# Gated feed-forward kernel: the first cond load halved over two queues, and a narrower first cond matmul

## What was changed

The load of cond and of the k = 0 norm weights (64 rows, 36 KB) is issued as two loads of 32 rows, one at the head of SyncE's queue and one at the head of ScalarE's, each with its own semaphore. The first x columns move from ScalarE's queue to the second place of SyncE's. The k = 1 up weights of the first block move from ScalarE's queue to SyncE's fifth place. The first cond matmul streams 16 columns (the batches) instead of 128; the second still streams 128. The warm-ups ahead of the first cond matmul go from five of 512 columns and one of 128 to four of 512; those behind it from one of 512 and two of 128 to one of 512 and one of 128.

```diff
--- before.py
+++ after.py
@@ -32,7 +32,7 @@
 
 FP16_BIAS = 1536.0
 ROUND_FP16 = ROUND + 0x6600
-WARM_LONG, WARM_SHORT, WARM_LAST = 5, 1, 2
+WARM_LONG, WARM_LAST = 4, 1
 RSQRT_SEED = float(0x5F3759DF)
 RSQRT_STEPS = 3
 
@@ -66,6 +66,7 @@
         up_sb = sb("up_sb", [P, UP_BLOCKS, K, BLOCK], F32)
         down_sb = sb("down_sb", [P, FCH, D], F32)
         cond_norm_sb = sb("cond_norm_sb", [C, batches + D], F32)
+        COND_ROWS = [slice(0, C // 2), slice(C // 2, C)]
         COND_FIRST = [slice(0, batches + P), slice(batches + P, batches + D)]
         norm_sb = cond_norm_sb[:, batches:batches + D].rearrange("c (k p) -> c k p", k=K)
 
@@ -136,7 +137,8 @@
                    3: xt_sb[:, :, :, :].rearrange("p o k t -> p (o k t)")[:, (bodies - 2) * K * body_tokens:]}
 
 
-        cond_loaded = [sem(f"cond_loaded{k}") for k in range(K)]
+        cond_loaded = sem("cond_loaded")
+        cond_rows_loaded = [sem(f"cond_rows_loaded{n}") for n in range(len(COND_ROWS))]
         up_first_loaded = [sem(f"up_first_loaded{n}") for n in range(len(FIRST_PIECES))]
         up_loaded = [sem(f"up_loaded{n}") for n in range(1, UP_BLOCKS)]
         down_loaded = sem("down_loaded")
@@ -330,9 +332,12 @@
-            sp.dma_start(cond_norm_sb[:, COND_FIRST[0]], cond_norm_t[:, COND_FIRST[0]]).then_inc(cond_loaded[0], 16)
-            sp.dma_start(cond_norm_sb[:, COND_FIRST[1]], cond_norm_t[:, COND_FIRST[1]]).then_inc(cond_loaded[1], 16)
+            sp.dma_start(cond_norm_sb[COND_ROWS[0], COND_FIRST[0]], cond_norm_t[COND_ROWS[0], COND_FIRST[0]])\
+                .then_inc(cond_rows_loaded[0], 16)
+            sp.dma_start(xt_sb[:, 0, 0, 0:TOK], x_cols[0, :, 0, 0:TOK]).then_inc(xt_first_loaded[0], 16)
+            sp.dma_start(cond_norm_sb[:, COND_FIRST[1]], cond_norm_t[:, COND_FIRST[1]]).then_inc(cond_loaded, 16)
             sp.dma_start(xt_sb[:, 0, 0, TOK:body_tokens], x_cols[0, :, 0, TOK:body_tokens]).then_inc(xt_first_loaded[1], 16)
+            sp.dma_start(up_sb[:, 0, 1, :], up_t[:, 0, 1, :]).then_inc(up_first_loaded[EXTRA + 1], 16)
             sp.dma_start(xt_sb[:, 0, 1, :], x_cols[0, :, 1, :]).then_inc(xt_loaded, 16)
             sp.dma_start(up_sb[:, 1, :, :], up_t[:, 1, :, :]).then_inc(up_loaded[0], 16)
             sp.dma_start(x_sb[:, 0:ROWS, :, :], x_rows[0:ROWS].rearrange("b p j d -> p b j d")).then_inc(x_loaded, 16)
@@ -419,8 +424,13 @@
 
             def scale_product(k):
 
-                pe.wait_ge(cond_loaded[k], 16)
-                nc.tensor.matmul(scale_ps[k][:, 0:P], norm_sb[:, k, :], cond_norm_sb[:, 0:P],
+                if k == 0:
+                    for rows_loaded in cond_rows_loaded:
+                        pe.wait_ge(rows_loaded, 16)
+                else:
+                    pe.wait_ge(cond_loaded, 16)
+                columns = batches if k == 0 else P
+                nc.tensor.matmul(scale_ps[k][:, 0:columns], norm_sb[:, k, :], cond_norm_sb[:, 0:columns],
                                  start=False, stop=True).then_inc(scale_ps_ready, 1)
 
             def first_body():
@@ -564,7 +574,6 @@
                 nc.tensor.matmul(scale_ps[k][:, 0:P], unit[:, :], unit[:, :], start=True, stop=False)
             pe.wait_ge(warm_ready, 1)
             warm_up(WARM_LONG, BLOCK)
-            warm_up(WARM_SHORT, P)
             scale_product(0)
             warm_up(1, BLOCK)
             warm_up(WARM_LAST, P)
@@ -699,8 +708,9 @@
                     if j == 2 and not last:
                         next_squares(i)
 
-            act.dma_start(xt_sb[:, 0, 0, 0:TOK], x_cols[0, :, 0, 0:TOK]).then_inc(xt_first_loaded[0], 16)
-            for n, (k, columns) in enumerate(FIRST_PIECES):
+            act.dma_start(cond_norm_sb[COND_ROWS[1], COND_FIRST[0]], cond_norm_t[COND_ROWS[1], COND_FIRST[0]])\
+                .then_inc(cond_rows_loaded[1], 16)
+            for n, (k, columns) in enumerate(FIRST_PIECES[:EXTRA + 1]):
                 act.dma_start(up_sb[:, 0, k, columns], up_t[:, 0, k, columns]).then_inc(up_first_loaded[n], 16)
             act.wait_ge(bias_ready, 1)
             nc.scalar.activation(gelu[:, 0, 0:1], round_bias[:, :], ACT.Gelu)
```

## The program it belongs to

```python
# x (16, 256, 256), cond (16, 64), norm_w (256, 64), up_w (2048, 256), down_w (256, 1024), all float32
scale = cond @ norm_w.T + 1.0
ms = mean(x * x, axis=-1, keepdims=True)
h = x * (scale[:, None, :] * rsqrt(ms + EPS))
u = h @ up_w.T
val, gate = split(u, 2, axis=-1)
h = val * gelu(gate)
hq = round(h * 127 / rowmax|h|) / (127 / rowmax|h|)      # one scale for each row
wq = clip(round(down_w / mean|down_w|), -1, 1) * mean|down_w|
y = hq @ wq.T + x
```

## The kernel as it stood

| | before |
|---|---|
| time, median of 3 | 215.47 us |
| time of the profiled execution | 215.43 us |
| its span | 213.6 us |
| TensorE matmul busy | 209.8 us (98%) |
| VectorE busy | 178.4 us (83%) |
| ScalarE busy | 143.4 us (67%) |
| share of TensorE in the chain that ended last | 98% |
| DMA share of the 16 engines from 3 to 14 us | 0.73 to 1.08 |

### One profiled run, no edit

The page is one execution under the profiler, slowest core; times in us unless marked ns, Lnnn a source line. Parts: engine busy times, 40 slices in busy tenths (PEclk is TensorE's granted clock), DMA queues, the critical chain, the costliest instruction groups (busy, mean ns, idle before and its releaser), DMA issues.

```text
span 213.6 us, 4160 instructions
## 1 busy us (share of the span) xinstructions
PE 209.8 (98%) x1069; PEld 172.0 (81%) x1069; DVE 178.4 (83%) x392; ACT 143.4 (67%) x204; POOL 24.4 (11%) x122
## 2 busy tenths in 40 slices
PE   8999999999999999999999999999999999999994
PEld 3888888788888888888888788888888888878884
DVE  1699999999898939979598877979689795998884
ACT  4369899998657947369476694567753696745631
POOL 1000331002300140001300032000410004000000
PEclk9999999999999999999999999999999999999999
DMA  5992004965496542963449533785229654254565
GB/s 138 364 412 83 2 0 97 287 150 111 98 289 154 152 98 67 253 156 117 98 153 210 141 122 63 252 190 147 62 60 274 151 139 92 69 85 133 175 109 179
DMA packets 75069, 31.69 MB, mean 148 GB/s; under 512 B 64560, under 2 KB 65712, under 8 KB 74928
## 3 DMA queue, kind: packets, MB, share of 16 engines
q1 hardware_dynamic: 74480, 30.88, 54.0%
q10 hardware_dynamic: 576, 0.66, 1.1%
HBM read 19.47 MB, written 12.06 MB: 148 GB/s over the span
## 4 chain that ended last, share of the span: by engine, by line
PE 98%; DVE 0%; issue 0%; POOL 0%; POOLq 0%
PE gate_ps L486 34%; PE val_ps L486 34%; PE y_ps L513 8%; PE gate_ps L431 3%; PE y_ps L431 3%; PE val_ps L431 3%; PE setup_ps L513 2%; PE spare_ps L513 2%; PE setup_ps L486 2%; PE y_ps L418 1%; PE setup_ps L431 1%; PE spare_ps L486 1%; PE spare_ps L431 1%; PE val_ps L599 0%; PE val_ps L584 0%; PE spare_ps L423 0%
## 5 line engine op out<-in xcount | busy, mean ns | idle before, releaser
L617 ACT ACTIVATE gelu<-gate_ps,rs 128x512 f32<-128x512 f32 x58 | 38.8, 676 | 33.4 <-PE gate_ps L486 29.8
L819 DVE TENSOR_TENSOR h<-val_ps,gelu 128x512 f32<-128x512 f32 x57 | 38.8, 680 | 18.1 <-PE val_ps L486 13.3
L626 ACT ACTIVATE h_round<-h,round_bias,quant 128x1024 f32<-128x1024 f32 x28 | 34.9, 1245 | 20.1 <-DVE quant L872 20.0
L486 PE MATMUL val_ps<-up_hi,xs_hi 128*128 128x512 f32 (+1 forms) x108 | 42.7, 395 | 0.0
L486 PE MATMUL gate_ps<-up_hi,xs_hi 128*128 128x512 f32 x108 | 42.0, 389 | 0.0
L486 PE MATMUL gate_ps<-up_hi,xs_lo 128*128 128x512 f32 x108 | 42.0, 389 | 0.0
L486 PE MATMUL gate_ps<-up_lo,xs_hi 128*128 128x512 f32 x108 | 42.0, 389 | 0.0
L486 PE MATMUL val_ps<-up_hi,xs_lo 128*128 128x512 f32 (+1 forms) x108 | 41.9, 388 | 0.0
L486 PE MATMUL val_ps<-up_lo,xs_hi 128*128 128x512 f32 (+1 forms) x108 | 41.9, 388 | 0.0
L636 ACT ACTIVATE h_int<-h_round 128x1024 bf16<-128x1024 f32 x30 | 41.0, 1366 | 0.9
L886 DVE STREAM_TRANSPOSE h_blocks<-h_int 128x512 int32<-128x512 int32 x30 | 33.4, 1112 | 1.3 <-ACT h_int L636 0.9
(11 more groups left out here) (148 smaller groups left out, 251.5 us busy)
## 6 DMA issues: line engine op xcount, KB each, us to landing
block_rows<-h_blocks SPq DMA_DIRECT2D x30, 256.0 KB, 2.2
h_q<-block_rows SPq DMA_DIRECT2D x120, 64.0 KB, 2.6
x_sb<-x_rows SPq DMA_DIRECT2D x8, 512.0 KB, 3.6
xt_sb<-x_cols SPq DMA_DIRECT2D x7, 512.0 KB, 4.6
y_rows<-x_sb SPq DMA_DIRECT2D x14, 256.0 KB, 2.4
up_sb<-up_t SPq DMA_DIRECT2D x3, 512.0 KB, 8.2
down_sb<-down_t SPq DMA_DIRECT2D x1, 1024.0 KB, 11.1
y_rows<-x_sb SPq DMA_DIRECT2D x4, 128.0 KB, 1.8
```

Source lines behind the costliest of these rows:

```text
L486: mm = nc.tensor.matmul(out[:, 0:columns.stop - columns.start], x_part, up_part[:, n, k, columns], start=(m == 0), stop=(m == len(every) - 1))
L617: nc.scalar.activation(gelu[:, gelu_slot(i, j, c), :], pair(i, j, c)[0][:, :], ACT.Gelu, scale=rs[:, j:j + 1]).then_inc(gelu_ready, 1)
L626: nc.scalar.activation(h_round[:, slot, :], h_of(i, j)[:, 0:FF], ACT.Identity, scale=quant[:, j:j + 1], bias=bias[:, :])\
L819: nc.vector.tensor_tensor(rows[:, columns], pair(i, j, c)[1][:, :], gelu[:, gelu_slot(i, j, c), :], ALU.mult)\
```

## Forecast, written ahead of the run

TensorE was taken to bound the kernel throughout. Load 0.2, narrow matmul 0.2 and one warm-up 0.1 us made 0.5 us at the head, about half counting at the lower clock: 215.2 us, range 214.6 to 215.9.

## On the chip

New time over old: 1.0063, so slower.

| | before | after |
|---|---|---|
| time, median of 6 runs each, same chip | 215.04 us (214.76 to 215.56) | 216.56 us (216.30 to 217.36) |
| ratio, 95% interval | | 1.0063 (1.0049 to 1.0078) |
| time of the profiled execution | 215.43 us | 217.36 us |
| its span | 213.6 us | 215.6 us |
| first gate matmul starts | 5.28 us | 5.82 us |

By the ratio the loss is 1.35 us (1.05 to 1.68); the two medians as they stand are 1.52 us apart. Of the twelve executions so timed, eleven took longer than the slowest of the 55 of the kernel before in this document (216.00 us). The first profiled execution of the changed kernel is the longest of its six; a second profile, of an execution of 216.54 us, is shown beside it.

The account below looks back on a forecast made before the run.

Parts of the forecast that it names:

- the assumption that the clock would rise when it did: TensorE's head: with the clock rising as before, about half of the 0.5 us counts, 0.25 to 0.3 us.
- the landing time of the first data: Before the first gate matmul: x columns land near 3.8, 2.4 us after issue; split weights no later than 4.54.
- The halved load: Ahead of the first cond product: cond's load there about 0.2 us sooner, at about 3.5 instead of 3.73.
- Streaming 16 columns: First cond product: 16 columns instead of 128 leave mainly two weight loads, saving some 0.2 of 0.72 us.
- the likeliest case: Whole kernel: clock rises as before, 215.2 us, 0.27 us less; chance of a time within 0.2% was 0.47.
- The later loads: Behind the head: later loads keep their order in bytes, and TensorE has slack for them; no size given.
- The way to the other side: TensorE's head: fewer warm-ups and a gap at 3.2 to 3.5 delay the clock about 2 us, costing 1 us: 216.4.

Follow-up runs that it names:

- TensorE's part alone: Kernel before with a 16-column first cond matmul and the fewer warm-ups, every load as before: 216.45 against 215.54 us, ratio 1.0043.
- the loads alone: Kernel before with only the changed loads, TensorE's matmuls and warm-ups as before: 217.24 against 215.54 us, ratio 1.0080.

## Review

### Why the prediction was wrong

The change halved cond's first load over the heads of both queues, put the first x columns second on SyncE's queue and the k = 1 weights fifth, made the first cond matmul 16 columns wide and took 512 + 128 columns of warm-ups ahead of it and 128 behind it. The prediction was 215.2 us (214.6 to 215.9), a small gain; measured were 216.56 us against 215.04 us, 1.35 us slower by the ratio (1.05 to 1.68), and 1.55 us slower when timed again.

The main cause is that TensorE's clock rises late, so that the first real matmuls run at 1.2 GHz. In two profiled executions of the changed kernel the clock rose at about 10.8 and 9.3 us, against 6.9 in the one of the kernel before. In the shorter of the two, 0.89 of the 1.37 us by which the head was behind was the same work at the lower clock, and in the longer 1.53 of 2.08; the rest, 0.48 and 0.54 us, was the later start.

The step that failed first is the assumption that the clock would rise when it did. The second is the landing time of the first data. With the first data in time the real work did start at 4.78 to 4.87 us, where 4.8 was forecast, and the kernel was still 0.73 to 0.93 us slower.

Step by step:

- The halved load was to be there 0.2 us sooner, at 3.5, as the load was read as what let the cond product go at 3.73. That reading was wrong. The whole load was there at about 3.5 (2.7 us after its issue at 0.74), the halves at about 2.5, and the product waited for the warm-ups: with the halved loads and all warm-ups kept it still started at 3.73. In the changed kernel it started at 3.19, when four warm-ups had ended. With the same four and cond whole it started at 3.51. So the term came out at 0.54 us instead of 0.2, and it needed both the shorter warm-ups and the halves.
- Streaming 16 columns was to save 0.2 us: right. The product took 0.54 instead of 0.72 us when this alone was changed, and the kernel then took 215.05 against 215.34 us (ratio 0.9980 to 1.0005), which is no clear gain.
- The x columns were to land near 3.8, and the split weights to come no later: wrong. The x columns were in use at 5.15 and the weights at 5.26, and TensorE idled 1.37 us. The 2.4 us from issue to landing had been read where the x columns were the head of a queue; as second behind a small load, issued at 1.20, they took 3.8. The weights were second on their queue before and after, and took 4.0 instead of 2.6. From 1.5 to 2.5 us 0.05 MB moved instead of 0.12. With cond whole and the x columns first on ScalarE's queue again both were in use by 4.21.
- The clock was to rise when it did: the assumption of the likeliest case, and wrong. With only the narrow matmul and the fewer warm-ups, and every load as before, the real work started 0.41 us sooner and the kernel was 0.93 us slower (0.45 to 1.40), the clock low until about 9.3. With three long warm-ups and the short one taken out and nothing else, it was 0.73 us slower (0.39 to 1.10). With all warm-ups kept and only the narrow matmul, it was not slower. So the missing warm-ups make this part of the loss. The Trainium skill, in "TensorE: Matmul & The Clock Gate", section "What's actually happening", says that the default state is throttled and that activity releases it. The runs agree in direction: less warm-up work made the kernel slower in both, and in the profile of the first the rise came 2.4 us later. The profile of the second is its fastest execution and rose at about 7.4, so it does not show a late clock.
- The later loads were to keep their order in bytes, with slack for them on TensorE: wrong too, though hidden in the changed kernel. With the changed loads, all warm-ups and two more, the clock was up by 5.65 and the kernel was still 0.86 us slower (0.54 to 1.18): VectorE got the x columns of k = 1 at 9.06 instead of 8.20, TensorE waited 0.42 us for them, and the seven matmuls behind took 0.66 us longer than before, as split operands came late.
- The way to the other side was named with its size: fewer warm-ups and a small gap at 3.2 to 3.5 make the clock rise about 2 us late, 1 us, 216.4 us. The late rise and its size came true, by 2.4 and 3.9 us in the two profiles. The gap did not: TensorE went from the warm-ups into the cond product without a pause, and paused for 1.3 to 1.4 us ahead of the gate matmuls. A gap of 0.34 us in that place, and a rise at about 9.3, came where only TensorE's part was changed. That the time of 216.4 us lay so near the measured one is in part luck, since the late first data, which it did not count, cost another 0.5 us.

What stays open: how the loss divides between missing warm-ups and late data in the typical execution. TensorE's part alone measured 0.93 us, the loads alone 1.72, the whole 1.35 to 1.55, so they do not add, and in the one profile of the loads alone, its fastest execution, the clock was early. Three more long warm-ups behind the cond product in the changed kernel left it 1.01 us slower (0.56 to 1.47), though the one execution in the record had an early rise. It was not tried which of halving cond and moving the x columns off the head of their queue delayed the first data, and why the weights took longer in an unchanged place is not shown.

### What to carry to other kernels

Warm-up matmuls ahead of the first real work are work with a price and a yield: count them as part of the path, and before removing one ask what the clock will be when the real work starts. A start 0.4 us earlier at half the clock lost 0.9 us here. A time from issue to landing holds for a load only while the loads around it stay: when the heads of both queues changed, the weights went from 2.6 to 4.0 us in the same place of the same queue. Check every consumer behind it. And where a wait is put down to a load, compare with the load's landing: here it had landed before, and the engine was still at other work.

### What the runs showed of the hardware

- Two small loads at the heads of two queues left the DMA engines thinly used for a microsecond: 0.05 MB from 1.5 to 2.5 us, against 0.12 MB with 36 KB on one head and 128 KB on the other. The Trainium skill, "DMA: Bandwidth & Descriptors", section "Rules for kernel authors", advises against splitting a transfer into halves of the partitions, as both share the same engines. Here the halves landed 1.6 to 2.0 us after issue in the two profiles of the changed kernel and the whole load 2.7 to 2.8 us after in the kernels that kept it, which that rule would not lead one to expect, but the loads behind them paid.
- The moment of the clock's rise differs between executions and kernels: about 4.7 us in one profile, 5.3 to 5.9 in three, 6.9 and 7.4 in two, 9.2 to 9.4 in three, 10.8 in one. The kernel with three long warm-ups missing spread over 1.6 us in twelve executions, the kernel before over 1.0 us in 23 and 1.3 us in 26. One profile is one draw of this, and in five of the ten the profiled execution was the fastest of its kernel.
- The rise does not follow from the length of the pause alone. With 0.34 us idle ahead of the cond product (TensorE's part alone changed) the clock was low until 9.3, with 1.09 us idle (warm-ups alone taken out) until about 7.4.
